# Projection and logits as three products of split factors, one probabilities' buffer and one pooling slab

**Trace summary.** One profiled execution on the slowest core, in us unless ns is written; L12 is line 12 of the kernel. 1 busy time (PEld: TensorE's weight loads), 2 busy tenths in 40 slices (PEclk: granted clock), 3 DMA queues, 4 the chain that ended last, 5 costly groups with the idle time before them and its releaser, 6 DMA issues.

```text
span 4827.5 us, 149590 instructions
## 1 busy us (share of the span) xinstructions
PE 4295.0 (89%) x56848; PEld 3586.0 (74%) x56848; DVE 4199.2 (87%) x6996; ACT 1629.6 (34%) x3334; POOL 2392.1 (50%) x1807
## 2 busy tenths in 40 slices
PE   0001999999999999999999999999999999999998
PEld 0001788888888888888888888888888888888886
DVE  7988788888888998888898888889888888888995
ACT  0000333333333333333333333333333333333332
POOL 0001455555555555555555555555555555555553
PEclk9999999999999999999999999999999999999999
DMA  9794888888888888888888888888888888888885
GB/s 362 304 356 180 231 245 240 241 241 240 243 241 234 243 240 240 241 244 238 242 240 242 237 240 243 237 240 242 240 242 236 241 240 241 240 246 235 242 241 170
DMA packets 1000848, 1180.41 MB, mean 245 GB/s; under 512 B 416580, under 2 KB 863944, under 8 KB 995784
## 3 DMA queue, kind: packets, MB, share of 16 engines
q1 hardware_dynamic: 715400, 607.59, 42.1%
q0 software_dynamic: 110656, 402.70, 25.4%
q10 hardware_dynamic: 174080, 160.50, 14.5%
HBM read 627.02 MB, written 220.18 MB: 175 GB/s over the span
## 4 chain that ended last, share of the span: by engine, by line
PE 77%; DVE 13%; DMA 5%; issue 4%; ACT 1%; DVEq 0%; SPq 0%; ACTq 0%; POOL 0%
PE psv L426 30%; PE psc L468 19%; PE psp L479 16%; PE psl L452 10%; DMA agvg<-in_x 4%; DVE xl L662 3%; DVE y L713 2%; DVE res L612 2%; PE psx L488 1%; DVE slab L612 1%; DVE tl L681 1%; DVE tl L670 1%; DVE res L721 1%; DVE slab L619 1%; ACT vtok L558 0%
## 5 line engine op out<-in xcount | busy, mean ns | idle before, releaser
L426 PE MATMUL psv<-wvh,xl 128*128 128x256 f32 (+1 forms) x3072 | 1158.5, 377 | 24.8 <-ACT vtok L558 23.3
L468 PE MATMUL psc<-agvg 126*32 126x78 f32 x40960 | 1115.0, 252 | 37.0 <-issue 20.1
L468 PEld LDWEIGHTS psc<-agvg 126*32 126x32 f32 x40960 | 987.8, 112 | 193.9 <-issue 117.1
L369 POOL TENSOR_TENSOR res<-res,pb 128x1024 f32<-128x1024 f32 (+1 forms) x256 | 637.9, 2492 | 879.8 <-DVE res L721 871.1
L426 PE MATMUL psv<-wvh,xh 128*128 128x256 f32 (+1 forms) x3072 | 1037.3, 338 | 0.0
L426 PE MATMUL psv<-wvl,xh 128*128 128x256 f32 (+1 forms) x3072 | 1037.0, 338 | 0.0
L479 PE MATMUL psp<-wp,y 128*128 128x256 f32 x4096 | 995.0, 386 | 4.2 <-DVE res L721 4.0
L662 DVE TENSOR_TENSOR xl<-xraw,xh 128x1024 fp32r<-128x1024 f32 x256 | 937.2, 3661 | 4.5 <-ACT xh L547 4.5
L479 PEld LDWEIGHTS psp<-wp,y 128*128 128x128 f32 x4096 | 737.1, 189 | 130.4 <-issue 48.9
L362 POOL DMA_DIRECT2D res<-in_x x254 | 183.5, 722 | 1027.9 <-DMA out_y<-res 1004.5
L426 PEld LDWEIGHTS psv<-wvh,xl 128*128 128x128 f32 x3072 | 579.7, 189 | 147.8 <-ACT vtok L558 67.2
(11 more groups left out here) (70 smaller groups left out, 4433.7 us busy)
## 6 DMA issues: line engine op xcount, KB each, us to landing
agvg<-in_x SPq DMA_DIRECT2D x32, 4096.0 KB, 12.7
slab<-in_x POOLq DMA_DIRECT2D x256, 512.0 KB, 6.7
xraw<-in_x SPq DMA_DIRECT2D x512, 256.0 KB, 5.5
res<-in_x POOLq DMA_DIRECT2D x254, 512.0 KB, 7.1
out_y<-res POOLq DMA_DIRECT2D x254, 512.0 KB
agvg<-vtok ACTq DMA_DIRECT2D x1024, 126.0 KB
agvg<-vtok SPq DMA_DIRECT2D x1024, 126.0 KB
scr_probs<-tl SPq DMA_DIRECT2D x256, 324.0 KB
```

The lines of the kernel that those rows point to most:

```text
L369: nc.gpsimd.tensor_tensor(tile, tile, pb[:].unsqueeze(1).unsqueeze(1).broadcast_to([P, 2, n, C]), ALU.add).then_inc(s_rb, 1)
L426: last = nc.tensor.matmul(psv[:, bank, at * C:(at + n) * C], x_part[:, k, 2 * a + row, first:first + P], w_part[:, a, ki, kj].rearrange("p ...
L468: last = nc.tensor.matmul(psc[part, s % 2, n // 4, 3 * GR * (g - g0):3 * GR * (g - g0 + 1)], vg[0:KP, k, g, n * HD:(n + 1) * HD], probs[:, n],
```

**Starting point.**

| | before |
|---|---|
| time, median of 3 (us) | 4827.65 |
| profiled execution: its time / its span (us) | 4829.09 / 4827.5 |
| PE busy | 4295.0 us (89%) |
| PE weight loads busy | 3586.0 us (74%) |
| DVE busy | 4199.2 us (87%) |
| ACT busy | 1629.6 us (34%) |
| POOL busy | 2392.1 us (50%) |
| granted TensorE clock | 0.997 |
| chain that ended last | PE 77%, DVE 13%, DMA 5%, issue 4%, ACT 1% |

**Task.**

```python
# x: (2, 256, 256, 256) f32, NHWC; 8 heads of 32; 3x3 windows, stride 2, padding 1
g = _gn(x)                                     # group norm, 32 groups over (H, W, C/32)
# logits from 2x2 means of g:
a = pooled(g).reshape(B, 128*128, C) @ attn_w.T + attn_b      # 648 = 8*9*9 per window
a = softmax(a.reshape(B, L, 8, 9, 9) * 32**-0.5, axis=-1)
# a value product for each of the 9 positions of the window:
v = einsum('blpi,poi->blpo', unfold(g), conv_w.reshape(9, 256, 256))
o = einsum('bnlpq,bnlqd->bnlpd', a, v)         # combination by the probabilities
y = fold(o)                                    # overlapping windows are added
out = x + y @ proj_w.T + proj_b
```

**Patch.** The projection and the logits become three products each of split factors, as the value products are. Their weights are split once at the start. For the logits the pooled values are rounded into `ph` by ACT and `pl` is computed by DVE (256 elements on each partition). For the projection the two finished columns of y are rounded into `yh` by ACT and `yl` is computed by DVE (1,024 elements); y3 now has three columns in place of six. The first half projection of t moves from step t+1 to step t, behind the third group of value products, and the second half stands in step t+1 where the first one stood; the result additions on DVE move with them. To make room, the probabilities have one buffer in place of two, the softmax takes its maximum and its sum with one `tensor_reduce` each in place of four additions or maxima of halves, and the pooling slab has one buffer, with its sums going to two small tiles. Not shown are the new semaphores, the loads and the splitting of the two weights at the start, where the statistics' temporary tiles lie, and the last column, which is done after the loop.

```diff
@@ -26,11 +27,11 @@
 EV = (2, 3, 5, 7, 9)
 VD = 16 * NG
 AD = 16 * (GT + 1)
-SM = 12
+SM = 6
 SCR = 128 * 664
 ODD = P + 1
 KJ_AT = (1, 2, 0)
-W_DMAS = 6
+W_DMAS = 4
 ZEROED = 7
 EPS = 1e-5
 SCALE = HD ** -0.5
...
@@ -110,8 +111,10 @@
-        wa = sb("wa", [P, 2, NA])
-        wp = sb("wp", [P, 2, C])
+        wah = sb("wah", [P, 2, NA], F32R)
+        wal = sb("wal", [P, 2, NA], F32R)
+        wph = sb("wph", [P, 2, C], F32R)
+        wpl = sb("wpl", [P, 2, C], F32R)
...
@@ -126,32 +129,37 @@
-        tl = sb("tl", [P, 2, NA])
-        half = sb("half", [P, 4, NF])
-        quart = sb("quart", [P, 2, NF])
-        one = sb("one", [P, 3, NF])
-        slab = sb("slab", [P, 2, 2, 2 * C])
+        tl = sb("tl", [P, NA])
+        one = sb("one", [P, 2, NF])
+        slab = sb("slab", [P, 2, 2 * C])
-        pooled = sb("pooled", [P, 2, 2, P])
-        y3 = sb("y3", [P, 2, 2, 3, YR])
+        ph = sb("ph", [P, 2, P], F32R)
+        pl = sb("pl", [P, 2, P], F32R)
+        sums = sb("sums", [P, 2, C])
+        y3 = sb("y3", [P, 2, 3, YR])
+        yh = sb("yh", [P, 2, 2, 2 * P], F32R)
+        yl = sb("yl", [P, 2, 2, 2 * P], F32R)
...
@@ -229,6 +247,11 @@
                 at = Q * (lo - (GT * g - 1))
                 src = vtok[lo:hi, r].rearrange("p q c -> p (q c)")
                 eng.dma_start(vg[at:at + Q * (hi - lo), k, g], src).then_inc(s_vg[k], 16)
+
+        def y_columns(t):
+
+            k = ring(t, 2)
+            return y3[:, :, 0:2 + k:1 + k, 1:1 + 2 * P]
 
         block = ctx.enter_context(nc.Block())
 
...
@@ -272,7 +295,7 @@
                 k = ring(t, 2)
                 wait(sp, s_sm, lin(t, SM, SM))
                 dst = bass.AP(scr.tensor, ring(t, 3) * SCR + NA, [[NA, P], [1, NA]])
-                sp.dma_start(dst, tl[:, k]).then_inc(s_as, 16)
+                sp.dma_start(dst, tl[:]).then_inc(s_as, 16)
 
             def load_probs(t):
                 k = ring(t, 2)
...
@@ -336,18 +365,18 @@
                 nc.gpsimd.tensor_tensor(cols, cols, mean, ALU.subtract).then_inc(s_xm, 1)
 
             def load_slab(t):
-                k, b = ring(t, 2), image(t)
-                wait(pool, s_um, lin(t, 1, -1))
+                b = image(t)
+                wait(pool, s_pa, lin(t, 2))
                 src = x[b].rearrange("(i e) w c -> i e (w c)", e=2)[:, :, bass.ds(lin(t, 2 * C, -2 * C * J * b), 2 * C)]
-                pool.dma_start(slab[:, k], src).then_inc(s_sl[k], 16)
+                pool.dma_start(slab[:], src).then_inc(s_sl, 16)
 
             def sum_slab(t):
                 k = ring(t, 2)
-                wait(pool, s_sl[k], pairs(t, 16, 16))
-                nc.gpsimd.tensor_tensor(slab[:, k, 0], slab[:, k, 0], slab[:, k, 1], ALU.add).then_inc(s_pa, 1)
+                wait(pool, s_sl, lin(t, 16, 16))
+                nc.gpsimd.tensor_tensor(slab[:, 0], slab[:, 0], slab[:, 1], ALU.add).then_inc(s_pa, 1)
+                wait(pool, s_pl, lin(t, 1, -1))
                 wait(pool, s_pa, lin(t, 2, 1))
-                nc.gpsimd.tensor_tensor(slab[:, k, 0, 0:C], slab[:, k, 0, 0:C], slab[:, k, 0, C:2 * C],
-                                        ALU.add).then_inc(s_pa, 1)
+                nc.gpsimd.tensor_tensor(sums[:, k], slab[:, 0, 0:C], slab[:, 0, C:2 * C], ALU.add).then_inc(s_pa, 1)
 
             def load_res(t):
                 k = ring(t, 2)
...
@@ -444,14 +473,15 @@
                 last.then_inc(s_vmm, 1)
 
             def logits(t):
-                k = ring(t, 2)
-                wait(pe, s_pu, lin(t, 1, 1))
+                wait(pe, s_pl, lin(t, 1, 1))
                 wait(pe, s_sm, lin(t, SM, 1 - SM))
                 for n in range(2):
-                    for a in range(2):
-                        last = nc.tensor.matmul(psl[:, n, 0:NA // 2], pooled[:, k, a],
-                                                wa[:, a, n * (NA // 2):(n + 1) * (NA // 2)],
-                                                start=(a == 0), stop=(a == 1))
+                    terms = [(p_part, w_part, a) for a in range(2)
+                             for p_part, w_part in ((pl, wah), (ph, wal), (ph, wah))]
+                    for m, (p_part, w_part, a) in enumerate(terms):
+                        last = nc.tensor.matmul(psl[:, n, 0:NA // 2], p_part[:, a],
+                                                w_part[:, a, n * (NA // 2):(n + 1) * (NA // 2)],
+                                                start=(m == 0), stop=(m == len(terms) - 1))
                 last.then_inc(s_l, 1)
 
             def combine(t, s):
...
@@ -470,14 +500,20 @@
                                                 start=True, stop=True, skip_group_check=True)
                 last.then_inc(s_c, 1)
 
+            def column_products(n, h, into):
+
+                terms = [(y_part, w_part, a) for a in range(2)
+                         for y_part, w_part in ((yl, wph), (yh, wpl), (yh, wph))]
+                for m, (y_part, w_part, a) in enumerate(terms):
+                    last = nc.tensor.matmul(psp[:, into], y_part[:, a, 1 - n, h * P:(h + 1) * P], w_part[:, a],
+                                            start=(m == 0), stop=(m == len(terms) - 1))
+                return last
+
             def project(t, h):
-                k = ring(t, 2)
-                wait(pe, s_ye, lin(t, 4, 4))
+                wait(pe, s_yl, lin(t, 1, 1))
                 wait(pe, s_ra, lin(t, 2, h))
                 for n in range(2):
-                    for a in range(2):
-                        last = nc.tensor.matmul(psp[:, n], y3[:, k, a, n, 1 + h * P:1 + (h + 1) * P], wp[:, a],
-                                                start=(a == 0), stop=(a == 1))
+                    last = column_products(n, h, n)
                 last.then_inc(s_pj, 1)
 
             def transpose_slab(t):
...
@@ -485,7 +521,7 @@
                 wait(pe, s_pa, lin(t, 2, 2))
                 wait(pe, s_pu, lin(t, 1))
                 for a in range(2):
-                    last = nc.tensor.transpose(psx[:, a * P:(a + 1) * P], slab[:, k, 0, a * P:(a + 1) * P], ident[:])
+                    last = nc.tensor.transpose(psx[:, a * P:(a + 1) * P], sums[:, k, a * P:(a + 1) * P], ident[:])
                 last.then_inc(s_um, 1)
 
             pe.wait_ge(s_st, STAT_DONE)
...
@@ -493,14 +529,14 @@
             pe.wait_ge(s_zero, ZEROED)
 
             def step(t):
-                here, ahead = present(t), present(t + 2)
+                here, ahead, behind = present(t), present(t + 2), present(t + -1)
                 if here:
                     combine(t, 0)
                     combine(t, 1)
                     combine(t, 2)
                     combine(t, 3)
-                if present(t + -1):
-                    project(t + -1, 0)
+                if behind:
+                    project(t + -1, 1)
                 if present(t + 4):
                     transpose_slab(t + 4)
                 if present(t + 3):
...
@@ -508,20 +544,18 @@
                 if ahead:
                     v_group(t + 2, 0)
                     v_group(t + 2, 1)
-                if present(t + -1):
-                    project(t + -1, 1)
+                    v_group(t + 2, 2)
+                if here:
+                    project(t, 0)
                 if ahead:
-                    v_group(t + 2, 2)
                     v_group(t + 2, 3)
                     v_group(t + 2, 4)
 
             run(pe, step)
-            pe.wait_ge(s_ye, 4 * NT)
+            pe.wait_ge(s_yl, NT + 1)
             pe.wait_ge(s_ra, 2 * NT)
             for h in range(2):
-                for a in range(2):
-                    last = nc.tensor.matmul(psp[:, h], y3[:, 1, a, 2, 1 + h * P:1 + (h + 1) * P], wp[:, a],
-                                            start=(a == 0), stop=(a == 1))
+                last = column_products(0, h, h)
             last.then_inc(s_pj, 1)
 
         def halves(a, k):
...
@@ -566,40 +604,51 @@
 
             def exp(t):
                 k = ring(t, 2)
-                wait(act, s_sm, lin(t, SM, 6))
-                nc.scalar.activation(tl[:, k], tl[:, k], ACT.Exp, scale=SCALE).then_inc(s_exp, 1)
+                wait(act, s_sm, lin(t, SM, 3))
+                nc.scalar.activation(tl[:], tl[:], ACT.Exp, scale=SCALE).then_inc(s_exp, 1)
 
             def pool_out(t):
                 k, b = ring(t, 2), image(t)
                 wait(act, s_um, lin(t, 1, 1))
-                wait(act, s_l, lin(t, 1, -1))
+                wait(act, s_l, lin(t, 1))
                 for a in range(2):
-                    last = nc.scalar.activation(pooled[:, k, a], psx[:, a * P:(a + 1) * P], ACT.Identity,
+                    last = nc.scalar.activation(sums[:, k, a * P:(a + 1) * P], psx[:, a * P:(a + 1) * P], ACT.Identity,
                                                 scale=pscale[:, b, a:a + 1], bias=pbias[:, b, a:a + 1])
                 last.then_inc(s_pu, 1)
+                wait(act, s_pu, lin(t, 1, 1))
```

(146 more changed lines are left out.)

**Effect.** Slower: a run takes 4.9% more time than it did.

The changed kernel takes 5065.87 us, the median of four runs (5051.99 to 5080.99), against 4826.26 us before: a ratio of 1.0494, with a 95% interval of 1.0471 to 1.0517. The change costs 240 us, or 0.94 us in each of the 256 steps. The forecast was 4,735 us.

The account below looks back on a forecast made before the run. TensorE was taken to set the pace at 16.95 us a step; of 0.75 us saved a step, about half was to survive VectorE's limit, 0.36 x 256 = 92 us off, giving 4,735 us, range 4,650 to 4,870 us.

Parts of the forecast that it names:

- TensorE's saving: On TensorE, shorter half projections (0.57 us) and logits (0.19 us) together save about 0.75 us a step, 190 us in 256 steps.
- VectorE's busy time: On VectorE, two reductions replace the softmax trees, y's low part is added; busy time stays near 15.3 us a step.
- about half of TensorE's saving should survive: VectorE's result is needed inside the same step, so of TensorE's 0.75 us a step 0.36 x 256 = 92 us come off.
- the 0.7 us of gaps: In VectorE's step, idle time of 0.7 us was added to the 15.3 us busy.
- The other side named in the prediction: Loop from y_out through both low parts, half projection and value products to next combination: about 17.8 us, some 5,040 us.
- the 16.2 us that the forecast left to TensorE: TensorE's step after the change: 16.95 us before, less the 0.75 us a step to be saved.
- its 4,880 us for half of the stretch: In the slower-side loop, the kernel time if half of GpSimd's stretch of both low parts comes.
- that the bias is released by the operation just ahead of y's low part: GpSimd's bias starts just ahead of y's low part on VectorE, which is given 3 us instead of 1.2 us undisturbed.
- The chance of a slower kernel: Probability that the changed kernel is slower: 0.18, against 0.76 for faster and 0.06 for the same.

**Why the prediction was wrong.**

**Main cause.** The changed kernel is 240 us slower because of the split of the projection and the places that its halves got with it. With the projection alone put back to f32 and to its old places, everything else of the change kept, the kernel takes 4724.41 us: 341 us less than the changed one and 101 us less than before. The largest part of the 341 us is that VectorE's new work, the low part of y above all, falls under GpSimd's. With GpSimd's bias and mean cut to one channel in 32, and the order kept, the time is 4836.81 us, 229 us less. With the low part of y and the bias taken apart, by putting the low part ahead of the result addition that releases the bias, the time is 4871.3 us, 195 us less. The low part fell from 2.73 to 1.24 us there, and PE's combination from 5.48 to 4.35 us. As the exchange also moved GpSimd's other work from the softmax's last multiplication (2.43 to 0.83 us) to the low part of x (1.24 to 2.23 us), and as the low part no longer stood behind the 0.68 us of the addition, the 195 us are the worth of the new order as a whole, not of the 1.5 us alone.

**TensorE's saving: the mechanism was right, the size too large.** Expected were 0.75 us a step. The projection's blocks fell by 0.30 us (0.57 expected), slab and logits by 0.15 (0.19 expected for the logits), 0.45 us together. Not expected was that the value products gain 0.2 us by following split logits instead of f32 ones. With the projection in f32 the whole gain of the rest arrived: PE's step went from 16.91 to 16.44 us and the time fell by 2%.

**VectorE's busy time: right in the sum by luck, wrong in its terms.** Forecast were 15.3 us a step, measured 843.73/55.5 = 15.2. The reductions of 648 elements take 1.43 and 1.40 us, not 0.8, as a reduction does not go at the rate of an operation of the same size with two inputs (0.82 us). Undisturbed, a tree of four operations costs 0.461 + 0.315 + 0.233 + 0.233 = 1.24 us, so a reduction is slightly dearer than its tree; what the sum's tree had more, 3.33 - 1.24 = 2.1 us, was GpSimd's stretch, and 1.6 us came back at the multiplication. The two reductions cost 1.2 us more than forecast and the multiplication 1.6 us more, while the low part of x, whose 3.69 us the forecast kept, fell by 2.45 us; these errors cancel.

**The step that failed** is the one from a busy time of 15.3 us, plus 0.7 of gaps, to "about half of TensorE's saving should survive". It took VectorE's busy time for what must fit into a step, while VectorE's program, with its waits for TensorE's combination and ScalarE's high part of y, had become the loop itself. In that loop every wait counts, and the 0.7 us of gaps were the term that was too small: by the waits of the changed kernel 53.0 us for y's high part, 60.4 for the combination, 26.2 for the exponential, 7.4 for others, together 147 us in 55.5 steps or 2.65 us. 15.2 + 2.65 and some gaps are the 18.0 us that were measured. A VectorE of nearly the same busy time (15.0 us a step before, 15.2 after) thus went from beside the pace to setting it. Before, the second result addition filled the wait for the exponential, and all of VectorE's results for the projection were due one step later.

**The other side named in the prediction came near, and its size by luck.** It was a loop over y_out, the low part of x, a result addition, the low part of y, half a projection, two groups of products and the next combination, of about 17.8 us and some 5,040 us; measured were 17.85 us a step over the whole kernel and 5,066 us. It counted 3.7 us for each low part. The low part of y took 2.73, and that of x 1.24, not stretched at all, since GpSimd's mean and slab sums, which had run beside it, came under the softmax's multiplication. With these two the same sum gives 14.4 us, less than the 16.2 us that the forecast left to TensorE, and no loss. For the same reason its 4,880 us for half of the stretch doesn't follow from its loop, which would be 15.3 us. What fills the real loop is the softmax, which this sum left out (some 7.5 us of VectorE's time: 0.82 + 1.43 + 0.83 + 1.40 + 0.60 + 2.43), and the path through the second half projection of the step before and ScalarE's high part of y. What was right is the disturbance: that the bias is released by the operation just ahead of y's low part was written in the prediction itself, and it comes in every step, by the order of the program. The chance of a slower kernel was put at 0.18 all the same.

**Rivals.** That TensorE sets the pace is out: without 24 of its 36 value products, 4.2 us of a step, only 0.74 us were gained (4875.81 us), at a lower granted clock (0.914 in place of 0.981). That the reductions, the single buffer of the probabilities or the single pooling slab cost the time is out: all of them are in the kernel of 4724.41 us. That the single buffer of y's high part is the main cause is out as well: with two buffers, and the low part of the logits' weights left out to make room, the time is 4988.93 us, 77 us less. The Trainium skill, SBUF — State Buffer, section "Who interferes with whom", says that a `tensor_tensor` with both inputs in SBUF contends with GpSimd's reads and that `tensor_reduce` does not on trn2. The traces agree in both: with GpSimd's bias and mean cut to one channel in 32, y's low part took 1.225 us in place of 2.73, and a reduction under the bias took 1.45 us against 1.42 without.

**What stays open** are the other 4871.3 - 4724.4 = 147 us of the projection's split (112 us, counted from the kernel with GpSimd nearly silent), and how the 341 us divide between the split itself and the move of the first half projection into the same step, which were only put back together. By the trace of the kernel with the exchange, VectorE waits 91.6 us in 58 steps for y's high part, and ScalarE has its five DMA issues of some 6 us ahead of it; with GpSimd nearly silent the same wait (107.1 us in 59 steps) kept the time at 4836.81 us. That this place is the cause was not shown: put ahead of the issues, with the exchange kept, the high part delays them, ScalarE's evacuations come late, TensorE pauses for 3 us in every step, and the kernel takes 5728.69 us.

**What to carry to other kernels.**

A new operation on an engine costs what it takes at the place where it runs: ask which instruction of the neighbour the operation just ahead of it releases, and whether the one stretches the other. When a result moves from "due next step" to "due in this step", add up the whole program of the engine that makes it, with its waits, and not its busy time against the period. A change of several parts is best tried part by part: here a gain of 101 us was hidden under a loss of 341 us.

**What the runs showed of the hardware.**

- Beside GpSimd's work, y's low part on VectorE (a `tensor_tensor` with two inputs in SBUF) was not slowed to a lower rate but waited the neighbour out. In 53 steps in which y's low part (1,024 elements, 1.23 us undisturbed) met GpSimd's bias (2.4 us) in the changed kernel, it ended 1.08 to 1.09 us behind the bias, in every one of them. The softmax's multiplication took 0.83 us in the 14 steps without a neighbour and 3.08 us on average in the other 39.
- A reduction of 648 elements to 72 on VectorE, reading with a stride of 72, takes 1.40 to 1.43 us in the changed kernel (1.35 to 1.45 us over all seven kernels that have it), 1.7 times an addition of 648 elements (0.82 us). GpSimd's bias beside it changes that by less than 0.1 us (1.446 us with it).
- Behind a pause in TensorE's work the granted clock can fall to 0.50, the lower of the two levels (1.2 GHz). In the kernel with the late DMA issues, TensorE paused for 2.5 to 3.6 us in each of 48 steps between 2000 and 3000 us, and the next six products took from 1.50 us (clock 1.00) to 2.73 us (clock 0.50), 2.2 us on average; they were at 0.50 from end to end in 15 of the 48. The mean granted clock of the whole kernel was 0.921.
- The five DMA issues of a step on ScalarE (four of 126 KB, one of 108 KB) hold its program for 4.5 to 7.3 us, 6.1 us on average over 55 steps of the changed kernel, at 0.8 to 3.5 us each, though the engine counts as idle; what stands behind them waits with no releaser in the profile but "issue".
